# Second cross attention of a two-layer decoder: unscaled probabilities, their sums from a column of ones in the values, division after turning back

**Profile.** One profiled execution on the slowest core, in us unless ns is written; L12 is line 12 of the kernel. 1 busy time (PEld: TensorE's weight loads), 2 busy tenths in 40 slices (PEclk: granted clock), 3 DMA queues, 4 the chain that ended last, 5 costly groups with the idle time before them and its releaser, 6 DMA issues.

```text
span 735.2 us, 9394 instructions; the slowest of 8 cores (719.9 to 735.2 us)
## 1 busy us (share of the span) xinstructions
PE 643.4 (88%) x3240; PEld 485.9 (66%) x3240; DVE 525.9 (72%) x822; ACT 357.3 (49%) x553; POOL 182.8 (25%) x139
## 2 busy tenths in 40 slices
PE   6967988999999886969999999967887894969998
PEld 3855544678878665758888888746764371657676
DVE  6794566457367777468988989867767659795494
ACT  5021565712215142357777777733447503756472
POOL 5752113223052117000013343045000007070000
PEclk9987998999999999777888888987978896999999
DMA  7367788221140335699998898836221193650742
GB/s 206 115 198 233 189 244 244 62 86 31 56 144 16 128 92 199 214 317 324 312 327 331 316 301 310 281 122 217 108 58 57 31 256 115 179 166 2 285 144 72
DMA packets 51302, 130.25 MB, mean 177 GB/s; under 512 B 6632, under 2 KB 26632, under 8 KB 41784
## 3 DMA queue, kind: packets, MB, share of 16 engines
q1 hardware_dynamic: 44792, 99.51, 43.3%
q0 software_dynamic: 4304, 26.22, 10.4%
q10 hardware_dynamic: 2160, 3.93, 1.4%
HBM read 110.84 MB, written 18.61 MB: 176 GB/s over the span
## 4 chain that ended last, share of the span: by engine, by line
PE 57%; issue 13%; DVE 11%; DMA 7%; POOL 6%; ACT 4%; SPq 2%; POOLq 0%; ACTq 0%; DVEq 0%
PE PSUM L449 40%; PE PSUM L466 4%; DMA RAW<-weights_in 3%; PE PSUM L780 2%; DMA QS<-MR 2%; POOL f_rows_in L1408 2%; PE PSUM L746 2%; PE PSUM L2187 2%; POOL QS L1419 1%; DVE WR L424 1%; DMA KS<-k_hl 1%; PE PSUM L768 1%; PE PSUM L960 1%; PE PSUM L1491 1%; DVE XT L2470 1%
## 5 line engine op out<-in xcount | busy, mean ns | idle before, releaser
L449 PE MATMUL PSUM<-WR,XT 128*128 128x512 f32 (+1 forms) x744 | 192.9, 415 | 9.0 <-DVE XT L476 8.3
L449 PEld LDWEIGHTS PSUM<-WR,XT 128*128 128x128 f32 x744 | 149.4, 208 | 39.6 <-issue 10.3
L449 PE MATMUL PSUM<-WR,SRC 128*128 128x512 f32 x336 | 82.6, 399 | 0.0
L438 POOL TENSOR_TENSOR WR<-RAW,WR 128x2048 fp32r<-128x2048 f32 (+1 forms) x18 | 57.8, 3225 | 65.5 <-DVE WR L424 65.3
L449 PEld LDWEIGHTS PSUM<-WR,SRC 128*128 128x128 f32 x336 | 62.8, 191 | 13.5 <-issue 1.0
L466 PE MATMUL PSUM<-ident,PB 128*128 128x128 f32 x296 | 46.6, 293 | 22.9 <-DVE PB L2518 6.5
L466 PEld LDWEIGHTS PSUM<-ident,PB 128*128 128x128 f32 x296 | 36.3, 149 | 34.2 <-DVE PB L2518 8.6
L829 DVE TENSOR_REDUCE nmx<-PSUM 128x1 f32<-128x384 f32 (+3 forms) x48 | 28.1, 598 | 31.3 <-PE PSUM L747 30.7
L471 ACT ACTIVATE XT<-PSUM 128x512 fp32r<-128x512 f32 x49 | 28.3, 598 | 45.2 <-PE PSUM L466 44.3
L438 DVE TENSOR_TENSOR WR<-RAW,WR 128x2048 fp32r<-128x2048 f32 (+1 forms) x24 | 48.8, 2051 | 0.5 <-ACT WR L431 0.5
L449 PE MATMUL PSUM<-KS,XT 128*128 128x512 f32 x168 | 45.0, 422 | 0.0
(11 more groups left out here) (313 smaller groups left out, 1312.0 us busy)
## 6 DMA issues: line engine op xcount, KB each, us to landing
RAW<-weights_in SPq DMA_DIRECT2D x35, 1024.0 KB, 7.7
Q<-weights_in SPq DMA_DIRECT2D x6, 1024.0 KB
AO<-weights_in SPq DMA_DIRECT2D x5, 1024.0 KB, 7.1
CT<-ctxT_in SPq DMA_DIRECT2D x17, 256.0 KB, 4.4
ROW<-weights_in SPq DMA_DIRECT2D x4, 1024.0 KB, 8.0
f_rows_in<-idle_rows SPq DMA_DIRECT2D x2, 1920.0 KB, 11.7
QS<-f_rows_in SPq DMA_DIRECT2D x15, 256.0 KB, 8.7
f_rows_out<-PB ACTq DMA_DIRECT2D x15, 256.0 KB
```

What stands on the lines that cost most here:

```text
L438: eng.tensor_tensor(dst, raw_place(chunk)[1][:, :, cols], hi, ALU.subtract).then_inc(*split_mark(lo_sem(chunk), chunk, part))
L449: ins = pe.matmul(dst, lhs(l, kb), rhs(r, kb), start=first and kb == 0 and n == 0, stop=last and kb == blocks - 1 and n == 2)
```

**Starting point.**

- time, median of 3 runs: 741.04 us (738.74 to 743.82)
- the profiled execution: 737.08 us
- its span, slowest core (4): 735.2 us
- spans of the 8 cores: 719.9 to 735.2 us
- busy PE, DVE, ACT, POOL over the span: 88%, 72%, 49%, 25%
- the stage, from the first query copy to the sum into `X`: 608.7 to 684.8 us

**Computes.**

```python
def attention(q, k, v):
    scores = jnp.einsum('bqhd,bkhd->bhqk', q, k) * scale
    probs = jax.nn.softmax(scores, axis=-1)
    return jnp.einsum('bhqk,bkhd->bqhd', probs, v)

q = rms_norm(linear(x, q_w, q_b), norm_q_w).reshape(B, L, NH, HD)          # NH = 16, HD = 32
k = rms_norm(linear(ctx_txt, k_w, k_b), norm_k_w).reshape(B, -1, NH, HD)
v = linear(ctx_txt, v_w, v_b).reshape(B, -1, NH, HD)
k_img = rms_norm(linear(ctx_img, k_img_w, k_img_b), norm_k_img_w).reshape(B, -1, NH, HD)
v_img = linear(ctx_img, v_img_w, v_img_b).reshape(B, -1, NH, HD)
out = (attention(q, k, v) + attention(q, k_img, v_img)).reshape(B, L, DIM)
return linear(out, o_w, o_b)

x = x + _L1_attn_ref(_layernorm(x, axis=-1), ...)
x = x + _L1_xattn_ref(_layernorm(x, axis=-1), ctx_2048, ...)     # the stage that is changed
x = x + _L1_ffn_ref(_layernorm(x, axis=-1), ...)
```

**Patch.** The values get a 33rd column for each head, which GpSimd fills with ones (with the row masks of image and text in the tile that is there twice). The exponentials are no longer summed by ScalarE, and VectorE no longer scales them. TensorE turns them as they are, and each value matmul takes 33 columns instead of 32, so that row 32 of its output is the sum. Image and text go to different columns of the accumulator bank, four heads fill one bank, two at partitions 0 to 32 and two at 64 to 96. For each four heads ScalarE copies the bank to `SUMS`, TensorE turns it back (four transposes), VectorE inverts the sums, multiplies, adds the two parts, TensorE turns the 128x128 result, and ScalarE and VectorE split it. A pair's value matmuls are issued in two parts (steps 0 to 4, then 5 to 8). Of the two turned banks of a head ScalarE copies one and VectorE the other. VectorE makes all six of its query copies before the first minimum, and takes the minima two heads ahead. The product with `X1o` is made of three blocks and, after the last four heads, one more. GpSimd waits for the last query copy (`query_lo`, 3) before it splits weights.

```diff
-        VB = sbuf("VB", [P, 9, 512])
+        VB = sbuf("VB", [P, 9 * NH * 33])
...
-            dst = VB[:, tile + (kind == "text"), :]
+            dst = V2[:, tile + (kind == "text"), :, 0:32]
+            by_head = lambda t: t.rearrange("p (h n) -> p h n", h=NH)
             v.wait_ge(*filled(key))
             v.wait_ge(*row_ready(name))
-            ins = v.tensor_tensor(dst, bank(key), row(name), ALU.add)
+            ins = v.tensor_tensor(dst, by_head(bank(key)), by_head(row(name)), ALU.add)
...
+        STEPS1 = [(kt, kt, 0) for kt in range(SPLIT + 1)] + [(kt, kt + 1, 1) for kt in range(SPLIT, NC)]
+        STEPS_A, STEPS_B = range(0, 5), range(5, len(STEPS1))
+        SUMS, OUT1, PART1 = AO[:, 0, :], AO[:, 2, :], MR[:, 2, 0:2 * P].rearrange("p (c f) -> p c f", c=2)
+        LAST1 = KB - 1
+
         def x1_pe_turns(pe, h):
-            pe.wait_ge(*when("x1_probs", h))
+            for part in range(2):
+                pe.wait_ge(*freed(("X1", "s", h, part)))
             for j in range(2):
                 turn(pe, ("X1", "pT", h, j), x1_probs(h)[:, j * 512:(j + 1) * 512], PT_RING2)
 
@@ -2414,22 +2422,42 @@
 
             return X[:, h % 4 * 2 - 4 + j, :] if h % 4 >= 2 else PB[:, 4 + h % 4 * 2 + j, :]
 
-        def x1_pe_values(pe, first):
-
-            key = ("X1", "acc")
-            if first == 0:
-                open_bank(pe, key, (6,))
-            for h in (first, first + 1):
+        def x1_pe_values(pe, p, steps):
+
+            m, half = divmod(p, 2)
+            key = ("X1", "acc", m)
+            if 0 in steps:
+                if half == 0:
+                    open_bank(pe, key, (6,))
+                if p == 0:
+                    pe.wait_ge(*when("x1_ones", 0))
+                for h in (2 * p, 2 * p + 1):
+                    for j in range(2):
+                        pe.wait_ge(*freed(("X1", "pT", h, j)))
+            for n in steps:
+                kt, tile, part = STEPS1[n]
+                cols = slice(256 * half + P * part, 256 * half + P * part + P)
                 for j in range(2):
-                    pe.wait_ge(*freed(("X1", "pT", h, j)))
-            steps = [(kt, 0) for kt in range(SPLIT + 1)] + [(kt, 1) for kt in range(SPLIT, NC)]
-            for n, (kt, part) in enumerate(steps):
-                for h in (first, first + 1):
-                    m, i = divmod(h, 4)
-                    ins = pe.matmul(bank(key)[32 * i:32 * i + 32, m * P:(m + 1) * P], VB[:, kt + part, h * 32:(h + 1) * 32],
-                                    x1_turned(h, kt // 4)[:, kt % 4 * P:(kt % 4 + 1) * P],
-                                    start=n == 0, stop=n == len(steps) - 1)
-            ins.then_inc(*mark("x1_pv", first // 2))
+                    ins = pe.matmul(bank(key)[64 * j:64 * j + 33, cols], V2[:, tile, 2 * p + j, :],
+                                    x1_turned(2 * p + j, kt // 4)[:, kt % 4 * P:(kt % 4 + 1) * P],
+                                    start=n in (0, SPLIT + 1), stop=n in (SPLIT, len(STEPS1) - 1))
+            if len(STEPS1) - 1 in steps:
+                ins.then_inc(*mark("x1_pv", p))
+
+        def x1_pe_back(pe, m):
+
+            key = ("X1", "back", m)
+            pe.wait_ge(*freed(("X1", "acc", m)))
+            ps = open_bank(pe, key, PT_RING2)
+            for n in range(4):
+                ins = pe.transpose(ps[:, n * P:n * P + 97], SUMS[0:97, n * P:(n + 1) * P], ident[0:97, 0:97])
+            ins.then_inc(*fills(key))
+
+        def x1_pe_out_turn(pe, m):
+
+            key = ("X1", "oT", m)
+            pe.wait_ge(*when("x1_out", m))
+            pe.transpose(open_bank(pe, key, PT_RING2)[:, 0:P], OUT1[:, m * P:(m + 1) * P], ident[:]).then_inc(*fills(key))
...
             x1_pe_scores(pe, 0)
             x1_pe_scores(pe, 1)
             keep_warm(pe, PT_RING2, 9)
-            for i in range(NH + 2):
-                if i == NH + 1:
-                    keep_warm(pe, S_RING, 5)
+            for i in range(NH + 3):
                 if i + 2 < NH:
                     x1_pe_scores(pe, i + 2)
                 if i >= 3 and i % 2:
-                    x1_pe_values(pe, i - 3)
-                elif i < 2:
+                    x1_pe_values(pe, (i - 3) // 2, STEPS_A)
+                elif i >= 4:
+                    x1_pe_values(pe, (i - 4) // 2, STEPS_B)
+                else:
                     keep_warm(pe, PT_RING2, 3)
+                if i >= 7 and i % 4 == 3:
+                    x1_pe_back(pe, (i - 7) // 4)
+                if i >= 8 and i % 4 == 0:
+                    x1_pe_out_turn(pe, (i - 8) // 4)
                 if i < NH:
                     x1_pe_turns(pe, i)
-            keep_warm(pe, S_RING, 7)
-            pe.wait_ge(*freed(("X1", "acc")))
+            key, own = ("X1", "y"), xtile(0)
+            for m in range(LAST1):
+                pe.wait_ge(*freed(("X1", "oT", m)))
             weights_ready(pe, "X1o")
-            key = ("X1", "y")
-            product(pe, open_bank(pe, key, S_RING), xtile(0), w("X1o")).then_inc(*fills(key))
+            ps = open_bank(pe, key, S_RING)
+            product(pe, ps, own, w("X1o"), blocks=LAST1, last=False)
+            x1_pe_back(pe, LAST1)
+            keep_warm(pe, S_RING, 5)
+            x1_pe_out_turn(pe, LAST1)
+            keep_warm(pe, S_RING, 2)
+            pe.wait_ge(*freed(("X1", "oT", LAST1)))
+            product(pe, ps, lambda hl, kb: own(hl, LAST1), lambda hl, kb: w("X1o")(hl, LAST1), blocks=1, first=False).then_inc(
+                *fills(key))
...
             x1_query_lo(v, 0)
             x1_query_lo(v, 1)
 
-            for i in range(NH + 1):
-                if i == 1:
-                    x1_query_lo(v, 2)
-                    x1_query_lo(v, 3)
-                if i < NH:
-                    for j in range(2):
-                        v.wait_ge(*filled(("X1", "s", i, j)))
-                    for part, cols in PARTS:
-                        ins = v.tensor_reduce(low[:, part, i:i + 1], x1_scores(i)[:, cols], AX.X, ALU.min)
-                    ins.then_inc(*mark("x1_low", i))
-                if i:
-
-                    h = i - 1
-                    for j in range(2):
-                        v.wait_ge(*freed(("X1", "s", h, j)))
-                    v.reciprocal(einv[:, :, h:h + 1], esum[:, :, h:h + 1]).then_inc(*mark("v_step", ("x1_inv", h)))
-                    v.wait_ge(*when("v_step", ("x1_inv", h)))
-                    for part, cols in PARTS:
-                        ins = v.tensor_scalar(x1_probs(h)[:, cols], x1_probs(h)[:, cols], einv[:, part, h:h + 1], None,
-                                              ALU.mult)
-                    ins.then_inc(*mark("x1_probs", h))
-            v.wait_ge(*when("x1_pv", NH // 2 - 1))
-            v.wait_ge(*when("x1_hi", 0))
-            v.tensor_tensor(XT[:, 1, :, 0:P], grid(bank(("X1", "acc"))), XT[:, 0, :, 0:P].bitcast(F32),
-                            ALU.subtract).then_inc(*frees(("X1", "acc")))
+            x1_query_lo(v, 2)
+            x1_query_lo(v, 3)
+            x1_dve_low(v, 0)
+            x1_dve_low(v, 1)
+            for h in range(NH):
+                if h + 2 < NH:
+                    x1_dve_low(v, h + 2)
+                if h >= 7 and h % 4 == 3:
+                    x1_dve_out(v, (h - 7) // 4)
+                if h >= 8 and h % 4 == 0:
+                    x1_dve_out_lo(v, (h - 8) // 4)
+                x1_turned_copy(v.tensor_copy, v, h, 1)
+            x1_dve_out_lo(v, LAST1 - 1)
+            x1_dve_out(v, LAST1)
+            x1_dve_out_lo(v, LAST1)
             add_to_x(v, OWN, ("X1", "y"))
 
-        def x1_act_turned(act, h):
-
+        def x1_dve_low(v, h):
             for j in range(2):
-                key = ("X1", "pT", h, j)
-                act.wait_ge(*filled(key))
-                if h >= 4:
-                    act.wait_ge(*when("x1_pv", h // 2 - 2))
-                act.activation(x1_turned(h, j), bank(key), ACT.Copy).then_inc(*frees(key))
+                v.wait_ge(*filled(("X1", "s", h, j)))
+            for part, cols in PARTS:
+                ins = v.tensor_reduce(low[:, part, h:h + 1], x1_scores(h)[:, cols], AX.X, ALU.min)
+            ins.then_inc(*mark("x1_low", h))
+
+        def x1_dve_out(v, m):
+
+            key = ("X1", "back", m)
+            v.wait_ge(*filled(key))
+            r = zden[:, m % 2, 0:8].rearrange("p (a c j) -> p a c j", a=2, c=2)
+            turned = bank(key).rearrange("p (a c j f) -> p a c j f", a=2, c=2, j=2)
+            v.reciprocal(r, turned[:, :, :, :, 32]).then_inc(*mark("v_step", ("x1_rcp", m)))
+            v.wait_ge(*when("v_step", ("x1_rcp", m)))
+            for c in range(2):
+                ins = v.tensor_tensor(PART1[:, c, :].rearrange("p (a j f) -> p a j f", a=2, j=2), turned[:, :, c, :, 0:32],
+                                      r[:, :, c, :].unsqueeze(3).broadcast_to([P, 2, 2, 32]), ALU.mult)
+            ins.then_inc(*frees(key))
+            v.wait_ge(*freed(key))
```

(89 more changed lines are left out.)

**Predicted.** VectorE and the order of hand-offs, not TensorE's rate, were taken to set the time where the change acts. Terms -9 -2.5 -6 +2.8 +1 gave -13.7, so 741 becomes 727 us, range 719 to 734.

**Outcome.** Change in run time: -2.9%.

| | before | after |
|---|---|---|
| time, median | 739.89 us (737.07 to 743.82, 4 runs) | 719.15 us (715.13 to 720.92, 4 runs) |
| ratio | | 0.971, 95% interval 0.9666 to 0.9753 |
| span, slowest core | 735.2 us | 713.3 us |

A forecast was written before the change was run, and what follows sets the result against it.

The forecast's parts named there:

- the front: Before the first minimum: six query copies, ahead of GpSimd's start, take 2.6 us; the first minimum starts 9 us earlier.
- The first turn of probabilities: After the first minimum: without scaling and half-clock warm-up matmuls, the distance falls from 6.0 to some 3.5 us, 2.5 gained.
- the tail: Last values to the sum into x, 4.6 us before: copy, transposes, reciprocal, products and turn in series add about 1 us.
- the size of the loop: First turn to last values, 52.6 us: 6 us of stalls go, most of 2.8 us of added work falls inside.
- added transposes: Turning sums back, 16 transposes at 0.14 us, and four turns of outputs add 2.8 us, most inside the loop.
- The stalls: In the loop of 52.6 us, eight pairs of heads need 46.4; the remaining 6 us are stalls that should go.
- What TensorE needs: In the loop: 5.8 us a pair of heads for values, turns and scores, 46.4 for eight; TensorE is then the limit.
- No stretched pass left: In the loop: scaling goes; its VectorE replacement reads PSUM, like minima that kept 1.28 us beside GpSimd; 6 us stalls go.
- The way to slower: In the loop: 33-column values or accumulator-bank waits stop TensorE each pair, clock halves, 18 us added: 745; slower had chance 0.03.

**Why the prediction was right in kind and too small in the loop.**

14 us less had been forecast, and 20.7 were measured. The forecast had the kind of gain and mis-sized the loop over the heads. Below, "stage" is from ScalarE's first pass on the turned query to the start of the sum into `X`, "front" its part to the first minimum, and "loop" its part from the first turn of probabilities to the end of the last values; lengths are of the median core.

**The main cause.** One engine held another up. GpSimd splits weights in ten passes, some 30 us in all, during the second cross attention, and a VectorE pass that reads and writes SBUF makes no headway while such a pass runs. With GpSimd's passes cut to 8 of 512 columns and nothing else changed, the kernel before took 713.3 us against 733.8 in the same job, and the stage 58.9 us instead of 78.7. That is 19.8 us for GpSimd alone. The change took the stage to 59.6 us, and there the same cut is worth only 3.1. So of the 19.1 us that the stage lost, 16.7 (19.8 less 3.1) are this contention, by two means that need each other. GpSimd's wait alone, in the kernel before, took 2.3 us off the stage; everything but the wait took off 7.2; both together took off 19.1.

- GpSimd waits until the query copies are done. Without that wait the kernel after took 725.2 us, its six copies 12.51 us instead of 2.63.
- The loop has no scaling pass that could be held. With a pass over the probabilities put back the kernel took 738.5 us, 0.4% more than before the change; with that pass but GpSimd's passes cut it took 713.8.
- The wait alone, in the kernel before, gave no measurable time: ratio 0.9986 (0.9956 to 1.0016). The front became 9.7 us shorter, and what follows it, to the last values, 7.4 us longer.

The trace shows what kind of pass is held. The two scalings of a head, 0.88 us when clear, took 4.31, and the first of them ended 0.15 us behind GpSimd's subtraction (timeline of core 4, kernel before):

```profile
643.57 4.52 POOL L438 TENSOR_TENSOR WR<-RAW,WR 128x2048 fp32r<-128x2048 f32 x1
...
644.46 4.31 DVE L2518 TENSOR_SCALAR PB<-PB,einv 128x257 f32<-128x257 f32 x2
```

Copies of 0.42 us took up to 4.6; an addition of two SBUF tiles, 0.29 us, took 3.14 in core 2 and up to 4.27 in others. Minima and copies that read PSUM kept their 1.28 and 0.69 us beside the same subtractions. In the five profiles in which GpSimd's passes are whole, 238 VectorE passes of this stage were stretched, in all 8 cores; every one reads and writes SBUF, and every one ended 0.14 to 0.42 us behind a GpSimd pass, a cast as well as a subtraction. In the kernel before, what the passes of a core lost so adds up to 20.2 us in the median core, beside the 19.8 by which the cut shortened the stage. The Trainium skill, page "SBUF — State Buffer", section "SBUF: two separate sides", says that VectorE and GpSimd share a pair of ports under an exclusive lock, held for the whole instruction by whichever starts first, which VectorE needs in a two-port mode or, against a GpSimd pass that reads SBUF, with two SBUF inputs. The addition agrees with the second case; for the copies and the scalings, with one SBUF input, the rows agree with the first case only if these ran in such a mode, which no row names.

**Right: the front.** It said that the six copies would take 2.6 us and the first minimum come 9 us earlier. They took 2.63, and it came 9.0 us earlier in the median core. The first turn of probabilities was to come another 2.5 us sooner; it was 2.3.

**Right: the tail.** About 1 us more was said from the last values to the sum into `X`, 1.25 measured (4.54 to 5.79).

**Wrong: the size of the loop.** The prediction had a loop of 52.6 us lose 6 us of stalls and gain 2.8 of added transposes, to 49.4. In the median core it went from 55.0 to 45.8. Three terms were mis-sized:

- *The stalls.* They were read in one core, the slowest, whose loop was the shortest of all eight (52.56 us; the others 54.6 to 55.5). The median core lost 8.6 us to them, 55.0 less the 46.4 that the kernel before needs with GpSimd cut.
- *What TensorE needs.* It was put at 5.8 us a pair of heads, 46.4 for eight, and 2.8 for the added transposes. That sum added the lengths of rows, and back-to-back matmul rows overlap: values of 1.29 us start 1.21 us before what follows, eight turns of 1.04 us only 0.80, scores of 0.71 us only 0.64. From start to start a pair takes 5.20 us, and turning back four heads' outputs adds 0.44, three times inside the loop. That makes 42.9, and with GpSimd cut the new loop took 42.7. TensorE was then the limit, as said, at 6.5 us less than said. That the old loop, undisturbed, did take the predicted 46.4 us was luck: a pair took 5.92 there, 0.73 of it a wait of TensorE for ScalarE's exponentials, for which nothing had been counted. No run shows which part of the change removed that wait. With a pass over the probabilities put back the new loop took 46.5, but with VectorE as its limit, which now also copies half of the turned banks.
- *No stretched pass left.* One was overlooked: the addition of image and text parts has both inputs in SBUF. Each core had one or two of these stretched, and with GpSimd cut the median core's loop was 3.1 us shorter.

The first two made the forecast too small by 2.6 (8.6 less 6) and 6.5 us (49.2 less 42.7), the third made it too large by 3.1; the loop gave 9.1 us instead of 3.2, and the stage 19.1 instead of 13.7. The rest of the measured 20.7 us lies outside the stage, where the arrival of the slowest core differs between executions by more than that; no run isolates it.

**The way to slower** that was named, values of 33 columns or waits for the accumulator bank stopping TensorE, did not happen: 36 value matmuls took 2.16 us before and after, and the granted clock was 1.00 all through the stage of the slowest core.

**What to carry to other kernels.**

Before moving weight splitting to GpSimd, list the VectorE passes that run beside it: in all these runs those from PSUM went through, and those from SBUF to SBUF were held for the rest of the GpSimd pass. Moving the GpSimd work later only moves the damage as long as such passes stand on the path; take them off the path first, then time it. For the size of a stall read all cores, and for the need of an engine take distances from start to start, not lengths of rows.

**What the runs showed of the hardware that was not expected.**

- A held VectorE pass can cost more than the time for which it is held. With the pass over the probabilities put back, the passes of the median core were held for 18.0 us in all, and GpSimd lengthened the stage by 23.2 us. Part of that is transposes at the lower clock behind TensorE's pauses (eight in 1.97 us instead of 1.04). In the kernel before the two agreed, 20.2 and 19.8 us.
- GpSimd lost little itself. Its subtraction of 2,048 columns took 4.49 to 4.62 us, and 4.71 to 4.73 once in each core with the pass put back. Its cast took 1.89 us, and up to 2.22 where it began beside a VectorE pass.
- In the kernel before, the cores' times in this stage agree within 0.1 us once GpSimd is out of it (58.87 to 58.93 us), and differ by 3 us with it (76.1 to 79.2). In the kernel after with the same cut, six cores took 56.3 to 56.9 us, and two some 58.2, as their TensorE had waited 1.64 and 1.68 us for the transfer that brings the keys.
